# Expert outputs scattered to token order by GpSimd, with the expert loop written out and the last weights split a stage later

## The chip, the core and the metric

The kernel runs on one core of a Trainium2 chip. The metric is the device time of one launch in microseconds (us), lower is better. The core's engines are TensorE (PE; its weight loads are PEld), VectorE (DVE), ScalarE (ACT), GpSimd (POOL) and SyncE (SP), which here only issues DMAs. Each engine runs its own program and they wait for each other by semaphores.

## What is computed

Two layers on 4096 tokens (64 sequences of 64) of width 128. Each layer is a cross attention and a mixture of experts, each behind a layer norm and added to the running x. What the change touches is the first mixture of experts and the place where its result is added:

```python
scores = jax.nn.softmax(xf @ gate_w.T + gate_b, axis=-1)
top_w, top_idx = lax.top_k(scores, K)                    # K = 2 of E = 8
top_w = top_w / (top_w.sum(-1, keepdims=True) + 1e-20)
...
h = jax.nn.silu((xf @ gw.T + gb) * (xf @ uw.T + ub))     # F = 408
return (acc + w[:, None] * (h @ dw.T + db), None)
...
x = x + _L0_ffn_ref(_layernorm(x, axis=-1), ...)
x = x + _L1_xattn_ref(ctx_1024, ctx_1024, _layernorm(x, axis=-1), ...)
x = x + _L1_ffn_ref(_layernorm(x, axis=-1), L1_ffn_gate_w, L1_ffn_w1, L1_ffn_w2)
```

## The kernel before

The kernel is a row of stages, written by hand for each engine; at the end of each stage all engines meet at a barrier. In order: `front` (first attention), `route0`, `experts0` (first mixture of experts), `attend1` (second attention), `route1`, `experts1` (second mixture of experts). Tokens are handled as 32 tiles of 128 rows, or as 8 groups (`GROUPS`) of 4 tiles (512 tokens). Matrix products of the experts are done in bf16 with each float32 operand cut into a high and a low half, three products for one.

**route0.** Class `Scores` norms the tokens, transposes them, and makes the gate scores, group by group. It also writes the normed rows in halves to memory (`rows_dram`). Into this loop, by `between`, TensorE and ScalarE put work on the experts' weights: each of 24 pieces (3 matrices of 8 experts) is turned by TensorE (`turn`), its high half copied by ScalarE (`high`), subtracted by TensorE (`cut`), its low half copied by ScalarE (`low`). Pieces 0 to 5 (`EARLY` = 6) lie in the loop, 6 to 11 before the counting matmuls (`COUNTED` = 12), 12 to 19 before the inversion (`NAMED` = 20), the rest behind it. SyncE loads an expert's three matrices into one of three buffers (`STAGED`) once the expert that was there has been turned. VectorE then picks the two best experts for each token and gives each (token, expert) pair a slot in a list sorted by expert (`T.slot`), padded so that every 256 slots belong to one expert (39 tiles of 256, `SLOT_TILES`). TensorE inverts this map with one-hot matrices (`named`, filled by ScalarE's `rows_named`), which gives `T.source`, the token of each slot. `T.owner` is the expert of each tile.

**experts0.** For each of the 39 tiles GpSimd gathers 256 rows by two indirect DMAs (`gather_rows`, up to 8 tiles ahead), TensorE turns them and multiplies (up, gate, down), ScalarE adds the gate bias and does silu, VectorE does the rest and writes `ys`. SyncE stores `ys` to `ys_dram` in the order of slots, with two buffers. All of it stands in a loop: seven tiles before it, then a body of 16 tiles run twice. At the head of each part every compute engine loads the owners it needs into registers (`owners_from`), each with a check of its bounds. In every fourth tile GpSimd also loads an expert's weights of the second mixture and splits them (`split`, into `T.W1` and `T.W2`).

**attend1.** For each group GpSimd gathers the two expert rows of every token by eight indirect DMAs from `ys_dram` at `T.slot`, VectorE adds them to x with their shares (`combined`), takes the norm's statistics (`sums`), GpSimd takes the root (`root`), VectorE applies it (`apply`, line 161), and the attention of the sequence pairs follows. GpSimd's program is in order: eight gathers of group g, then the root of group g - 1.

## Time and profile before

| | us |
|---|---|
| median of 3 runs | 879.01 (878.8 to 881.46) |
| the profiled execution, its own time | 878.45 |
| its span, first to last instruction | 876.5 |
| PE busy | 664.1 (76%) |
| DVE busy | 622.9 (71%) |
| ACT busy | 532.0 (61%) |
| POOL busy | 363.2 (41%) |

### The profile page before, as it was taken

The numbers are of one execution on the slowest core, as the hardware profiler recorded it, in microseconds if no ns is written. First come the engines' busy times: TensorE is split into PE (matmuls) and PEld (weight loads), VectorE is DVE, ScalarE is ACT, GpSimd is POOL, SyncE is SP. The second block draws the span as 40 slices with busy tenths as digits, with TensorE's granted clock in tenths as the row PEclk, the third lists the DMA queues.
The fourth block names the chain that finished last, engine by engine and source line by source line (L and its number), as shares of the span: only waits on it lengthen the run. The fifth ranks groups of instructions, "written<-read, shape, count | busy, mean of one in ns | idle before, by whom it ended". The sixth has DMA issues, their size and how long they took to land. (4 is left out here: it accounts for less than half of the span.)

```text
span 876.5 us, 24912 instructions
## 1 busy us (share of the span) xinstructions
PE 664.1 (76%) x8097; PEld 567.0 (65%) x8098; DVE 622.9 (71%) x1732; ACT 532.0 (61%) x1065; POOL 363.2 (41%) x427
## 2 busy tenths in 40 slices
PE   5679999999679558699959991277657243999977
PEld 3459999999568448698958990255447121677665
DVE  7957777777585926588838881467758389699987
ACT  4647767767436727588838880154433089888863
POOL 6345555555361048887727104777507000000000
PEclk8879999999758878899979996678995555899999
DMA  7897799983054212342313212222100120000002
GB/s 200 106 118 111 111 112 109 112 109 33 0 142 121 65 46 78 83 111 75 89 37 73 45 32 64 57 72 66 43 1 0 27 76 0 1 0 0 0 26 72
DMA packets 78416, 57.53 MB, mean 66 GB/s; under 512 B 13824, under 2 KB 73632, under 8 KB 78208
## 3 DMA queue, kind: packets, MB, share of 16 engines
q1 hardware_dynamic: 71360, 42.65, 28.3%
q0 software_dynamic: 5824, 13.51, 6.3%
q8 instruction: 47, 0.77, 0.4%
q10 hardware_dynamic: 1152, 0.33, 0.2%
q14 instruction: 33, 0.27, 0.1%
HBM read 26.10 MB, written 9.39 MB: 40 GB/s over the span
## 5 line engine op out<-in xcount | busy, mean ns | idle before, releaser
L914 POOL DMA_INDIRECT part_xs<-rows_dram,part_source x78 | 81.3, 1043 | 84.2 <-DVEq L1181 41.6
L402 POOL TENSOR_TENSOR front_split<-front_probs,front_split 128x512 bf16<-128x512 f32 x64 | 72.9, 1159 | 81.4 <-ACT front_probs L661 81.4
L1337 ACT ACTIVATE experts_gated<-experts_g_ps,build_gb 102x256 f32<-102x256 f32 x156 | 64.9, 467 | 50.8 <-PE experts_g_ps L1309 49.1
L1429 POOL DMA_INDIRECT attend_rows<-ys_dram,build_slot x64 | 64.0, 999 | 68.3 <-POOLq L117 49.8
L1370 DVE SCALAR_TENSOR_TENSOR experts_z<-experts_u_ps,build_ub,experts_gated 102x256 f32<-102x256 f32 x156 | 67.6, 478 | 19.8 <-issue 9.2
L1321 PE MATMUL experts_y_ps<-part_WD,experts_hh 102*128 x936 | 63.0, 221 | 8.6 <-issue 6.7
L1309 PE MATMUL experts_g_ps<-experts_xt,part_WG 128*102 128x256 bf16 x468 | 67.8, 284 | 1.5 <-issue 1.3
L1309 PE MATMUL experts_u_ps<-experts_xt,part_WU 128*102 128x256 bf16 x468 | 66.1, 279 | 0.0
L1321 PEld LDWEIGHTS experts_y_ps<-part_WD,experts_hh 102*128 102x128 bf16 x936 | 56.7, 98 | 13.4 <-issue 10.8
L1362 DVE TENSOR_TENSOR experts_hh<-experts_hidden,experts_hh 102x512 bf16<-102x512 f32 x78 | 57.9, 782 | 3.0 <-ACT experts_hidden L1346 2.9
L658 ACT ACTIVATE front_split<-front_st 128x512 bf16<-128x512 f32 x64 | 38.4, 600 | 28.9 <-PE front_st L522 28.9
L1309 PEld LDWEIGHTS experts_g_ps<-experts_xt,part_WG 128*102 x468 | 53.8, 133 | 2.1 <-issue 1.9
L1309 PEld LDWEIGHTS experts_u_ps<-experts_xt,part_WU 128*102 x468 | 54.5, 130 | 0.1
L1343 ACT ACTIVATE experts_hh<-experts_z 102x512 bf16<-102x512 f32 x78 | 48.9, 627 | 8.6 <-DVE experts_z L1370 7.0
L1892 DVE TENSOR_TENSOR experts_hh<-experts_hidden,experts_hh 128x512 bf16<-128x512 f32 x64 | 44.3, 693 | 10.9 <-ACT experts_hh L1839 10.2
L1785 PE MATMUL experts_banks<-experts_XG,build_W 128*128 (+1 forms) x192 | 46.0, 392 | 5.8 <-DVE experts_XG L1871 5.8
L1828 ACT CAST experts_XG<-experts_banks 128x512 f32 (+1 forms) x16 | 38.3, 2510 | 19.9 <-PE experts_banks L1771 19.8
L651 ACT COPY front_scores<-front_st 128x512 f32<-128x512 f32 x64 | 37.7, 588 | 20.2 <-PE front_st L492 20.1
L1799 PEld LDWEIGHTS experts_banks<-build_W,experts_hh 128*128 128x128 bf16 x768 | 44.5, 98 | 6.7 <-issue 4.3
L1799 PE MATMUL experts_banks<-build_W,experts_hh 128*128 (+1 forms) x768 | 46.6, 219 | 2.3 <-DVE experts_Y L1887 2.3
L1346 ACT ACTIVATE experts_hidden<-experts_z 102x512 f32<-102x512 f32 x78 | 48.1, 617 | 0.0
L492 PE MATMUL front_st<-front_Q,front_Wrel 96*128 96x32 bf16 x1024 | 46.4, 193 | 0.0
(321 smaller groups left out, 1777.1 us busy)
## 6 DMA issues: line engine op xcount, KB each, us to landing
front_K<-front_k_planes SPq DMA_DIRECT2D x96, 128.0 KB, 4.9
front_Q<-front_q_planes SPq DMA_DIRECT2D x96, 64.0 KB, 4.8
ys_dram<-experts_ys SPq DMA_DIRECT2D x39, 128.0 KB
experts_w<-in_L_ffn_w_dram POOLq DMA_DIRECT2D x16, 256.0 KB, 3.6
front_scores<-in_ctx_dram SPq DMA_DIRECT2D x8, 256.0 KB, 4.9
build_X<-in_x_dram SPq DMA_DIRECT2D x8, 256.0 KB, 5.2
rows_dram<-build_XHL SPq DMA_DIRECT2D x8, 256.0 KB, 3.2
attend_cg<-build_ctxT SPq DMA_DIRECT2D x8, 256.0 KB, 2.4
```

Source lines behind the costliest of these rows:

```text
L402: pool.tensor_tensor(by_half(split[w][:, 1, :], part), by_bank(probs[:, part, :]), by_half(split[w][:, 0, :], part), ALU.subtract).then_in ...
L492: last = pe.matmul(by_pair(u, part)[:, :, :, i:i + 2], Wrel[:, (part * SEQ // 2 + i) // 2, :, :].rearrange("r h j -> r (h j)"), q4[:, :, : ...
L914: pool.indirect_dma_start(T.xs[q % AHEAD][:, s, :], None, T.rows_dram[:, :], bass.IndirectOffsetOnAxis(ap=T.source[:, b:b + 1].bitcast(U32 ...
L1309: last = pe.matmul(ps[j][0:R0, c * ST:(c + 1) * ST], one(W[:, wh, ds(e, 1), cc * R0:(cc + 1) * R0]), xt[v][:, xh, :], start=(n == 0), stop ...
L1321: last = pe.matmul(y_ps[u][:, sub, :], hh[u][:, xh, c, sub * P:(sub + 1) * P], one(T.WD[:, wh, ds(e, 1), c * P:(c + 1) * P]), start=(c == ...
L1337: last = act.activation(gated[j][:, c * ST:(c + 1) * ST], g_ps[j][0:R0, c * ST:(c + 1) * ST], ACT.Identity, bias=one(T.gb[:, ds(e, 1), j * ...
L1343: act.activation(hh[v][:, 0, j * HC:(j + 1) * HC, :].rearrange("p c t -> p (c t)"), z[j][:, :], ACT.Silu).then_inc(high, 1)
L1346: act.activation(hidden[j][:, :], z[j][:, :], ACT.Silu).then_inc(silu_ready, 1)
L1362: dve.tensor_tensor(h[:, 1, :], hidden[j][:, :], h[:, 0, :], ALU.subtract).then_inc(low, 1)
L1370: last = dve.scalar_tensor_tensor(z[j][:, c * ST:(c + 1) * ST], u_ps[j][0:R0, c * ST:(c + 1) * ST], one(T.ub[:, ds(e, 1), j * HC + c:j * H ...
L1429: pool.indirect_dma_start(rows[g % 2][:, t, k, :], None, T.ys_dram[:, :], bass.IndirectOffsetOnAxis(ap=T.slot[:, k, g * G + t:g * G + t + ...
L1799: last = pe.matmul(bank[4 + w][:, m * P:(m + 1) * P], hh[w][:, xh, c, m * P:(m + 1) * P], flat2(T.W2[:, wh, ds(ee, 1), c * P:(c + 1) * P]) ...
```

## The change

Three things are changed together.

In route0 the weight pieces leave the score loop (`between` is gone, the loop is the plain one that route1 also uses); 8 pieces stand ahead of the counting matmuls and 12 between them and the inversion. The token number is carried with 128 added, so that an empty slot reads as 0. Besides `T.source` there is `T.dest`, the row of a new table `yt_dram` for each slot: the first choice of token t goes to row 128 + t, the second to row 128 + 4096 + t, and padding slots to spare rows behind.

In experts0 the 39 tiles are written out, with owners loaded 16 at a time and without the check of bounds. GpSimd scatters each half tile of `ys` by an indirect DMA at `T.dest`, three tiles behind the gathers, from six buffers (`KEPT`); SyncE has nothing left to do.

In attend1 SyncE loads plain rows of `yt_dram`, two DMAs per group of 256 KB each, and GpSimd, in place of the gathers, splits the weights of the second mixture, one expert after each root.

The core of the diff:

```diff
@@ -904,7 +893,7 @@
 
 
 STAGED = 3
-EARLY, COUNTED, NAMED = 6, 12, 20
+COUNTED, NAMED = 8, 20
 
 
...
@@ -1004,12 +991,9 @@
                     e = n // 3
                     v = e % STAGED
                     pe.wait_ge(w_in[v], 48 * (e // STAGED + 1))
-                    if n < EARLY + 2:
-                        at_least(pe, w_low, n - 1)
-                    elif n < EARLY + 4:
+                    if n < 2:
                         pe.wait_ge(sc.xt_copied, GROUPS)
-                    else:
-                        pe.wait_ge(w_low, n - 3)
+                    at_least(pe, w_low, n - 3)
...
@@ -1177,8 +1146,13 @@
                 dve.wait_ge(inverted, 1)
                 chain(dve.tensor_copy(source_f[:, :], inv_ps[:, 0:BLOCKS]))
                 chain(dve.tensor_tensor(source_f[:, :], inv_ps[:, BLOCKS:2 * BLOCKS], source_f[:, :], ALU.add))
-                chain(dve.tensor_copy(T.source[:, :], source_f[:, :]))
+                chain(dve.tensor_scalar(token_f[:, :], source_f[:, :], float(-P), None, ALU.add))
+                chain(dve.tensor_copy(T.source[:, :], token_f[:, :]))
+                chain(dve.tensor_scalar(T.source[:, :], T.source[:, :], NT - 1, None, ALU.bitwise_and))
                 dve.sem_inc(source_ready, 1)
+                chain(dve.scalar_tensor_tensor(token_f[:, :], source_f[:, :], 0.0, spare[:, :], ALU.is_equal, ALU.mult))
+                chain(dve.tensor_tensor(source_f[:, :], source_f[:, :], token_f[:, :], ALU.add))
+                chain(dve.tensor_copy(T.dest[:, :], source_f[:, :]))
 
 
...
@@ -1198,18 +1172,12 @@
...
-        ys = [a.sb(f"ys{v}", [P, SUB, D]) for v in range(2)]
+        ys = [a.sb(f"ys{v}", [P, SUB, D]) for v in range(KEPT)]
...
 
-        def owners_from(eng, first, back, count):
+        OWNERS = 16
+
+        def owners_from(eng, first):
 
             _, values = nc.values_load_multi_w_load_instructions(
-                T.owner[0:1, ds(first, count + back)], engines=[eng.engine], min_val=0, max_val=E - 1)
-            return lambda n: values[n + back]
-
-        HEAD, BACK = RING - 1, 3
+                T.owner[0:1, first:min(first + OWNERS, SLOT_TILES)], engines=[eng.engine], min_val=0, max_val=E - 1,
+                skip_runtime_bounds_check_because="an owner counts the experts that begin at or below a tile, less one")
+            return values
...
             def run(eng):
-                def some(first, back, count, start):
-                    owner = owners_from(eng, first, back, count) if experts else None
-                    for n in range(count):
-                        step(start + n, (n if back == 0 else HEAD + n) % RING, lambda ago, n=n: owner(n - ago))
-                some(0, 0, HEAD, 0)
-                with eng.Fori(0, (SLOT_TILES - HEAD) // BODY) as it:
-                    some(it * BODY + (HEAD - BACK), BACK, BODY, it * BODY + HEAD)
-                if experts:
-                    owner = owners_from(eng, SLOT_TILES - BACK, BACK, 0)
-                for n in range(tail):
-                    step(SLOT_TILES + n, (SLOT_TILES + n) % RING, lambda ago, n=n: owner(n - ago))
+                owner = {}
+                for n in range(SLOT_TILES + tail):
+                    if experts and n % OWNERS == 0 and n < SLOT_TILES:
+                        for i, value in enumerate(owners_from(eng, n)):
+                            owner[n + i] = value
+                    step(n, n % RING, lambda ago, n=n: owner[n - ago])
+                    if experts:
+                        owner.pop(n - 2, None)
             return run
...
-            @block.sync
-            def _(sp):
-                def step(q, u, _):
-                    if live(q - LAG):
-                        sp.wait_ge(y_ready, q - LAG + 1)
-                        w = (u - LAG) % 2
-                        sp.dma_start(T.ys_dram[ds((q - LAG) * ST, ST), :].rearrange("(s p) d -> p s d", p=P),
-                                     ys[w][:, :, :]).then_inc(ys_out[w], 16)
-                steps(step, False, LAG)(sp)
-                for v in range(2):
-                    sp.wait_ge(ys_out[v], 16 * ((SLOT_TILES + 1 - v) // 2))
...
+                def scatter(q):
+                    pool.wait_ge(y_ready, q + 1)
+                    for sub in range(SUB):
+                        n = q * SUB + sub
+                        pool.indirect_dma_start(
+                            T.yt_dram[:, :], bass.IndirectOffsetOnAxis(ap=T.dest[:, n:n + 1].bitcast(U32), axis=0),
+                            ys[q % KEPT][:, sub, :], None).then_inc(ys_out[q % KEPT], 16)
+                for q in range(FETCHED, RING):
                     gather_rows(pool, T, q)
-                    if q >= RING and q % 4 == 0:
-                        split(q // 4 - 2)
+                for q in range(SLOT_TILES + LAG):
+                    if q + RING < SLOT_TILES:
+                        pool.wait_ge(xt_done, q + 1)
+                        gather_rows(pool, T, q + RING)
+                    if q >= LAG:
+                        scatter(q - LAG)
+                for v in range(KEPT):
+                    pool.wait_ge(ys_out[v], 16 * SUB * ((SLOT_TILES + KEPT - 1 - v) // KEPT))
 
...
@@ -1375,8 +1325,9 @@
                     if live(p - 2):
                         e = owner(2)
                         dve.wait_ge(y_done, p - 1)
-                        at_least(dve, ys_out[u], 8 * (p - u) - 16)
-                        dve.tensor_tensor(ys[u][:, :, :], y_ps[u][:, :, :],
+                        q = p - 2
+                        at_least(dve, ys_out[q % KEPT], 16 * SUB * (q // KEPT))
+                        dve.tensor_tensor(ys[q % KEPT][:, :, :], y_ps[u][:, :, :],
                                           T.db0[:, ds(e, 1), :].to_broadcast([P, SUB, D]), ALU.add).then_inc(y_ready, 1)
                 steps(step)(dve)
...
@@ -1413,6 +1373,11 @@
                 def body(it):
                     for v in range(2):
                         g = 2 * it + v
+                        at_least(sp, combined, g - 1)
+                        for k in range(TOPK):
+                            sp.dma_start(rows[v][:, :, k, :],
+                                         T.yt_dram[ds(g * GT + P + k * NT, GT), :].rearrange("(t p) d -> p t d", p=P))\
+                                .then_inc(rows_in[v], 16)
                         at_least(sp, v_done, g - 1)
                         at_least(sp, k_done, g - 1)
                         sp.dma_start(cg[v][:, :], T.ctxT[:, ds(g * GT, GT)]).then_inc(cg_in[v], 16)
@@ -1420,18 +1385,25 @@
 
             @block.gpsimd
             def _(pool):
-
-                for g in range(GROUPS + 1):
-                    if g < GROUPS:
-                        at_least(pool, combined, g - 1)
-                        for t in range(G):
-                            for k in range(TOPK):
-                                pool.indirect_dma_start(
-                                    rows[g % 2][:, t, k, :], None, T.ys_dram[:, :],
-                                    bass.IndirectOffsetOnAxis(ap=T.slot[:, k, g * G + t:g * G + t + 1].bitcast(U32), axis=0))\
-                                    .then_inc(rows_in[g % 2], 16)
-                    if g:
-                        ln.root(pool, g - 1, (g - 1) % 2)
...
+                        .then_inc(w_low, 1)
+                load(0)
+                for g in range(GROUPS):
+                    ln.root(pool, g, g % 2)
+                    split(g)
 
```

Three places where the change moves instructions. The first is TensorE in route0, in and after the score loop; `route_s_ps` is written by the gate scores, `route_xt_ps` and `route_ring` by the turns of weight pieces (`route_up`, `route_gp`, `route_down` are the loaded matrices) and the cuts (`route_minus`). Before:

```order
L847 MATMUL route_s_ps<-build_gateT,route_xnT 128x8 x4
L1018 MATMUL route_ring<-build_identF,route_up 128x102 x4
L839 MATMUL route_xt_ps<-build_identF,route_ln_xn 128x128 x4
L847 MATMUL route_s_ps<-build_gateT,route_xnT 128x8 x4
L1018 MATMUL route_ring<-build_identF,route_gp 128x102 x4
L1027 MATMUL route_ring<-part_WU,route_minus 128x408
L839 MATMUL route_xt_ps<-build_identF,route_ln_xn 128x128 x4
L847 MATMUL route_s_ps<-build_gateT,route_xnT 128x8 x4
L1018 MATMUL route_ring<-build_identF,route_down 102x128 x4
L1027 MATMUL route_ring<-part_WG,route_minus 128x408
L839 MATMUL route_xt_ps<-build_identF,route_ln_xn 128x128 x4
L847 MATMUL route_s_ps<-build_gateT,route_xnT 128x8 x4
```

And after the change, where the loop ends and the pieces begin:

```order
L840 MATMUL route_xt_ps<-build_identF,route_ln_xn 128x128 x4
L848 MATMUL route_s_ps<-build_gateT,route_xnT 128x8 x4
L78 REGISTER_ALU
L78 COMPARE_AND_BRANCH
L848 MATMUL route_s_ps<-build_gateT,route_xnT 128x8 x4
L1002 MATMUL route_xt_ps<-build_identF,route_up 128x102 x4
L1002 MATMUL route_xt_ps<-build_identF,route_gp 128x102 x4
L1011 MATMUL route_xt_ps<-part_WU,route_minus 128x408
L1002 MATMUL route_ring<-build_identF,route_down 102x128 x4
L1011 MATMUL route_xt_ps<-part_WG,route_minus 128x408
L1002 MATMUL route_ring<-build_identF,route_up 128x102 x4
```

Turns and cuts of the first pieces stood between the score matmuls and now follow the last of them.

The second place is GpSimd at the head of experts0; `part_xs` holds gathered rows, `experts_w` the loaded weights of the second mixture, `build_W` their halves. Before:

```order
L1264 DMA experts_w<-in_L_ffn_w_dram 128x512
L1265 DMA experts_w<-in_L_ffn_w_dram 128x4x128
L914 DMA part_xs<-rows_dram,part_source 128x256 x14
L1264 DMA experts_w<-in_L_ffn_w_dram 128x512
L1265 DMA experts_w<-in_L_ffn_w_dram 128x4x128
L1272 CAST build_W<-experts_w 128x512
L1273 CAST build_W<-experts_w 128x512
L1275 TENSOR_TENSOR build_W<-experts_w,build_W 128x512
L1276 TENSOR_TENSOR build_W<-experts_w,build_W 128x512
L914 DMA part_xs<-rows_dram,part_source 128x256 x8
L1264 DMA experts_w<-in_L_ffn_w_dram 128x512
```

And after:

```order
L903 DMA part_xs<-rows_dram,part_source 128x256 x20
L1221 DMA yt_dram<-experts_ys,part_dest 18304x128 x2
L903 DMA part_xs<-rows_dram,part_source 128x256 x2
L1221 DMA yt_dram<-experts_ys,part_dest 18304x128 x2
L903 DMA part_xs<-rows_dram,part_source 128x256 x2
L1221 DMA yt_dram<-experts_ys,part_dest 18304x128 x2
L903 DMA part_xs<-rows_dram,part_source 128x256 x2
```

The weight loads and splits are gone from the stage, twenty gathers come in a row (eight of them in the loop), and then a pair of scatters stands behind each pair of gathers.

The third is GpSimd in attend1; `attend_ln_var` and `attend_ln_rstd` are the root. Before:

```order
L1429 DMA attend_rows<-ys_dram,build_slot 128x128 x16
L152 TENSOR_TENSOR attend_ln_var<-attend_ln_mv,build_eps 128x4
L155 TENSOR_TENSOR attend_ln_rstd<-attend_ln_var,build_half 128x4
L1429 DMA attend_rows<-ys_dram,build_slot 128x128 x8
L152 TENSOR_TENSOR attend_ln_var<-attend_ln_mv,build_eps 128x4
L155 TENSOR_TENSOR attend_ln_rstd<-attend_ln_var,build_half 128x4
```

And after:

```order
L1389 DMA attend_w<-in_L_ffn_w_dram 128x512
L1390 DMA attend_w<-in_L_ffn_w_dram 128x4x128
L153 TENSOR_TENSOR attend_ln_var<-attend_ln_mv,build_eps 128x4
L156 TENSOR_TENSOR attend_ln_rstd<-attend_ln_var,build_half 128x4
L1389 DMA attend_w<-in_L_ffn_w_dram 128x512
L1390 DMA attend_w<-in_L_ffn_w_dram 128x4x128
L1397 CAST build_W<-attend_w 128x512
L1398 CAST build_W<-attend_w 128x512
L1400 TENSOR_TENSOR build_W<-attend_w,build_W 128x512
L1401 TENSOR_TENSOR build_W<-attend_w,build_W 128x512
L153 TENSOR_TENSOR attend_ln_var<-attend_ln_mv,build_eps 128x4
L156 TENSOR_TENSOR attend_ln_rstd<-attend_ln_var,build_half 128x4
```

The eight gathers ahead of each root are gone, and the load of the next expert's weights and the split of this one stand behind it.

## Rows read from the trace of the kernel before

**Rows 1.** Busy time by stage: engine busy us (instructions), granted clock, DMA share, GB/s.

```profile
322.00:534.90 212.90, 176.75 (x2028) 170.75 (x2028) 150.94 (x312) 149.38 (x313) 121.01 (x122) 0.92 0.27 69
534.90:654.00 119.10, 64.29 (x352) 48.34 (x352) 64.69 (x248) 42.41 (x113) 73.96 (x80) 0.80 0.18 53
```

**Rows 2.** Timeline of TensorE in experts0: start us, us, what, [idle before].

```profile
363.82 0.60 PE L1296 MATMUL experts_xt_ps<-build_identB,part_xs 128*128 128x128 bf16 x4 [6.91 <-issue]
...
448.96 0.61 PE L1296 MATMUL experts_xt_ps<-build_identB,part_xs 128*128 128x128 bf16 x4 [11.21 <-issue]
```

**Rows 3.** The owner load's line, 350 to 370 us: ns min/median/max.

```profile
L1222 PEldq TENSOR_LOAD <-build_owner x1: 1848/1848/1848, 356.3 to 356.3; - x1
```

**Rows 4.** Timeline of VectorE in experts0, the write of `ys`, four of 39.

```profile
410.22 0.42 DVE L1379 TENSOR_TENSOR experts_ys<-experts_y_ps,build_db 128x256 f32<-128x256 f32 x1 [0.17 <-issue]
415.58 0.42 DVE L1379 TENSOR_TENSOR experts_ys<-experts_y_ps,build_db 128x256 f32<-128x256 f32 x1 [0.63 <-PE experts_y_ps L1321]
419.91 0.43 DVE L1379 TENSOR_TENSOR experts_ys<-experts_y_ps,build_db 128x256 f32<-128x256 f32 x1 [0.24 <-PE experts_y_ps L1321]
...
530.49 0.42 DVE L1379 TENSOR_TENSOR experts_ys<-experts_y_ps,build_db 128x256 f32<-128x256 f32 x1 [2.13 <-PE experts_y_ps L1321]
```

**Rows 5.** Groups by line, 345 to 500 us: busy us, mean ns, idle before.

```profile
L914 POOL DMA_INDIRECT part_xs<-rows_dram,part_source x60 | 63.5, 1059 | 37.4 <-PE experts_xt_ps L1296 23.6 <-issue 13.7
```

**Rows 6.** Gathers of attend1: the group of 549 to 633 us, and one in the timeline.

```profile
L1429 POOL DMA_INDIRECT attend_rows<-ys_dram,build_slot x54 | 54.5, 1009 | 15.8 <-issue 15.8
...
536.86 0.95 POOL L1429 DMA_INDIRECT attend_rows<-ys_dram,build_slot  x1 [0.30 <-issue]
```

**Rows 7.** Timeline of VectorE in attend1: first combining, then three of eight normalisings.

```profile
546.85 2.38 DVE L1553 SCALAR_TENSOR_TENSOR build_X<-attend_rows,build_share,build_X 128x128 f32<-128x128 f32 x8 [15.93 <-DMA attend_rows<-ys_dram,build_slot]
...
556.71 1.26 DVE L161 TENSOR_SCALAR attend_ln_xn<-build_X,attend_ln_mv,attend_ln_rstd 128x128 f32<-128x128 f32 x4 [6.04 <-POOL attend_ln_rstd L155]
...
627.67 1.11 DVE L161 TENSOR_SCALAR attend_ln_xn<-build_X,attend_ln_mv,attend_ln_rstd 128x128 f32 x4 [3.29 <-POOL attend_ln_rstd L155]
...
636.38 1.11 DVE L161 TENSOR_SCALAR attend_ln_xn<-build_X,attend_ln_mv,attend_ln_rstd 128x128 f32<-128x128 f32 x4 [0.40 <-POOL attend_ln_rstd L155]
```

**Rows 8.** Timeline of VectorE: first statistics and last scores, route0 and route1.

```profile
241.96 0.87 DVE L141 BATCH_NORM_STATS2 route_ln_stats<-build_X 128x6 f32<-128x128 f32 x4
...
273.50 0.19 DVE L826 TENSOR_TENSOR route_SC<-route_s_ps,build_gb 128x32 f32<-128x32 f32 x1 [1.74 <-PE route_s_ps L847]
...
655.36 0.87 DVE L141 BATCH_NORM_STATS2 route_ln_stats<-build_X 128x6 f32<-128x128 f32 x4
...
682.61 0.19 DVE L829 COPY route_SC<-route_s_ps 128x32 f32<-128x32 f32 x1 [1.51 <-PE route_s_ps L847]
```

**Rows 9.** Timelines of TensorE and ScalarE in route0: piece 18, naming, inversion.

```profile
291.79 1.14 PE L1018 MATMUL route_ring<-build_identF,route_up 102*128 102x102 f32 x8 [0.71 <-DMA route_down<-in_L_ffn_down_w_dram]
...
295.38 2.38 ACT L1096 ACTIVATE route_named<-build_W,build_iotaP 128x2496 bf16<-128x2496 bf16 x1
...
302.70 2.36 ACT L1096 ACTIVATE route_named<-build_W,build_iotaP 128x2496 bf16<-128x2496 bf16 x1
...
309.23 3.97 PE L1055 MATMUL route_tot_ps<-route_named,build_W 128*128 128x156 bf16 x32 [2.49 <-issue]
```

**Rows 10.** DMA issues of the whole run: count, KB, median us to landing.

```profile
build_X<-in_x_dram SPq DMA_DIRECT2D x8, 256.0 KB, 5.2
...
attend_rows<-ys_dram,build_slot POOLq DMA_INDIRECT x64, 2.5
```

**Rows 11.** Timelines of GpSimd and VectorE around one weight split in experts0.

```profile
426.84 0.59 POOL L1264 DMA_DIRECT2D experts_w<-in_L_ffn_w_dram  x1
...
430.92 1.60 POOL L1276 TENSOR_TENSOR build_W<-experts_w,build_W 128x512 bf16<-128x512 f32 x1
...
429.87 1.64 DVE L1362 TENSOR_TENSOR experts_hh<-experts_hidden,experts_hh 102x512 bf16<-102x512 f32 x1
...
434.34 1.28 DVE L1362 TENSOR_TENSOR experts_hh<-experts_hidden,experts_hh 102x512 bf16<-102x512 f32 x2
```

More of the change, by code:

```diff
@@ L830, in vector, with tensor @@
         groups(dve, step, 4, 3)
-    def tensor(self, pe, between=None):
+    def tensor(self, pe):
         def step(s, v):
@@ L849, in step, with scalar @@
                 last.then_inc(self.s_done, 1)
[L850 to L862 removed]
+        groups(pe, step, 4, 1)
+    def scalar(self, act):
         def body(it):
             for v in range(2):
[L866 to L872 removed]
+                g = 2 * it + v
+                act.wait_ge(self.xt_done, g + 1)
+                at_least(act, self.s_done, g - 1)
+                act.copy(self.xnT[v][:, :], self.xt_ps[v][:, :]).then_inc(self.xt_copied, 1)
+                act.copy(self.T.XHL[:, ds(g * G, G), 0, :], self.ln.xn[v][:, :, :]).then_inc(self.high, 1)
+        rounds(act, GROUPS // 2, body)
 class Chain:
@@ L986, in _ @@
                                  T.XHL[:, g * G:(g + 1) * G, :, :].rearrange("p t a d -> p t (a d)")).then_inc(rows_out, 16)
-                    if g == 6:
-                        load(3)
-                for e in range(4, E):
+                for e in range(STAGED, E):
                     load(e)
@@ L1034, in split @@
                             cut(n - 1)
-                def between(s):
-                    n = s - 3
-                    if n >= 0:
-                        turn(n)
-                    if n >= 1:
-                        cut(n - 1)
-                sc.tensor(pe, between)
-                cut(EARLY - 1)
-                split(EARLY, COUNTED)
+                sc.tensor(pe)
+                split(0, COUNTED)
                 pe.wait_ge(chosen_ready, 1)
@@ L1278, in _ @@
-                load(0)
-                for q in range(FETCHED, SLOT_TILES):
-                    at_least(pool, xt_done, q - RING + 1)
-                    gather_rows(pool, T, q)
-                    if q >= RING and q % 4 == 0:
-                        split(q // 4 - 2)
+                def scatter(q):
[5 more added lines that the diff above has]
+                            ys[q % KEPT][:, sub, :], None).then_inc(ys_out[q % KEPT], 16)
@@ L1392, in attend1, with one @@
         rows = [a.sb(f"rows{v}", [P, G, TOPK, D]) for v in range(2)]
+        w1 = [a.sb(f"w1{v}", [P, F1]) for v in range(2)]
+        w2 = [a.sb(f"w2{v}", [P, C1, P]) for v in range(2)]
+        w_in = [a.sem(f"w_in{v}") for v in range(2)]
+        w_high, w_low = a.sem("w_high"), a.sem("w_low")
+        w1_d = I["L1_ffn_w1"]
+        w2_d = I["L1_ffn_w2"].rearrange("e (c p) d -> e p c d", p=P)
+        def one(ap):
+            return ap.rearrange("p a n -> p (a n)")
         cg, qT, kT, V = ([a.sb(f"{n}{v}", [P, GT]) for v in range(2)] for n in ("cg", "qT", "kT", "V"))
@@ L1556, in step @@
                             dve.wait_ge(done, s + 1)
-                        dve.tensor_copy(ln.scratch[:, 0:1], rows[v][:, 0, 0, 0:1])
+                        dve.tensor_copy(ln.scratch[:, 0:1], T.half[:, 0:1])
                         ln.sums(dve, s, v)
```

90 lines of the change are left out of this document (29 added, 61 removed).

## The prediction, made before the changed kernel was run

> **What bounds the kernel now.** The chain of waits reaches back only to 654 us, where the stage route1 begins: the stages are cut apart by barriers, so each is read by itself. The change touches route0 (240.9 to 322.0), experts0 (322.0 to 534.9) and attend1 (534.9 to 654.0). The busy table of these stretches gives the sizes [rows 1]: experts0 has TensorE busy 176.8 of 212.9 us and GpSimd 121.0, attend1 has no compute engine above 65 of 119.1 us and GpSimd at 74.0.
>
> In experts0 the timeline shows what the table hides: TensorE stands still for 6.91 us where its loop is entered and for 11.21 us where it is taken the second time [rows 2], released by nothing but itself ("issue"). There lie the load of the owner registers, 1.85 us for 19 of them [rows 3], their 38 bounds instructions, and the branch. Between these holes a tile takes 4.33 us (415.58 to 419.91), and 5.36 us (410.22 to 415.58) where GpSimd splits a weight [rows 4]. GpSimd is never the limit there: of its waits 23.6 us are for TensorE, and an indirect DMA costs it 1.059 us and 13.7/48 = 0.285 us ahead of the next, 1.34 together [rows 5].
>
> In attend1 it is the limit. Eight gathers per group at 1.009 + 0.29 us [rows 6] are 10.4 us, and VectorE waits for GpSimd's rstd 3.29 us in the seventh group. In the eighth, with no gather left, it waits 0.40 us and the group took 636.38 - 627.67 = 8.71 us [rows 7]. The first group is gathered at 546.85 and normalised only at 556.71, 6.04 us of that spent waiting for GpSimd, which is busy with the gathers of group 1.
>
> **The change part by part.** Sums are made against the profiled execution: span 876.5, own time 878.45. The median of the runs is 879.0; I add the difference in span to that.
>
> *route0.* Six weight pieces leave the score loop. Its length with them: 241.96 to 273.50, 31.5 us. The same loop without them stands in route1: 655.36 to 682.61, 27.3 us [rows 8]. So scores come 4.3 us earlier. But eight pieces now stand in front of the counting matmuls (six before), all after the scores, so of the 4.3 us VectorE's long chain keeps, as I estimate, 1.5. What is late next is ScalarE. It names the rows only after piece 19, and piece 18 waited for its DMA even before (0.71 us at 291.79). That load is issued when piece 11 has been turned, and the load before it when piece 8 has, now behind the counting; both come some 4.4 us later. So naming starts near 299.9 (before 295.38), and its last part, which began at 302.70, near 307.2 [rows 9]. The second half of TensorE's inversion began at 309.23, 3.97 us long; now both halves run back to back from 307.4, ending near 315.3 at the old pace, 313.5 if the clock rises in between (before 313.2). Three more small VectorE instructions before the source is ready add about 0.4. I take +1.7 us; bounds -3 (VectorE's chain alone decides) and +4. The destinations are formed behind the source, under the four first gathers, and cost nothing; uncovered they would be 0.7.
>
> *experts0, what goes.* The holes at loop entry and second turn: 6.91 + 11.21 = 18.1 us of TensorE, and a small one at the exit. Three straight owner loads of 16 registers come instead, at most 1.85 us each, without bounds instructions. The weight splits leave (one tile in four back from 5.36 to 4.33 us), and SyncE's stores.
>
> *experts0, what comes.* Two scatters per tile on GpSimd's queue, 78 in all. Before shows no scatter. The nearest rows are the gathers of equal packets (512 bytes, 128 rows): 0.95 + 0.30 = 1.25 us undisturbed (the one at 536.86 [rows 6]), 1.34 in this stage. I take 1.34. A tile then needs four, 5.36 us, against TensorE's 4.33. So the limit moves to GpSimd. In numbers, from the stage's start at 322.0: twelve gathers ahead, 16.1 us, 338.1; three more pairs, 346.1; then 28 steps with a pair of gathers and a pair of scatters, 150.1, 496.2. Six result buffers let tile 33 be written when scatter 27 has landed (2.5 us [rows 10]): 498.7. After the last gather GpSimd needs 2.68 us per tile and TensorE's 4.33 decides: five tiles, 520.4 (before 530.49 [rows 4]). TensorE's two owner loads lie in its slack. Behind tile 38 stand its addition 0.42, a scatter pair 2.68, its landing 2.5 and the barrier, about 1.1: attend1 starts at 527.1 instead of 534.9, **-7.8 us**. With 1.25 us the same sum gives 515.9 or -19.0. The upper end is the scatter rival below.
>
> *attend1, first group.* SyncE's first issue came at the stage's start, 534.9; now two row loads of 256 KB stand before it. An equal load of 512-byte rows landed in 5.2 us under the crowd of the start, an indirect one in 2.5 [rows 10]; halfway is 3.9, with 1.1 for two issues 5.0, where the gathers took 11.9 (546.85 - 534.9). From combining to normalising 9.86 - 6.04 = 3.8 us of work and an estimated 1.4 for the root, 5.2. Normalising at +10.2 instead of +21.8: **-11.6 us**.
>
> *attend1, seven groups more.* Before: 636.38 - 556.71 = 79.7 us. The floor is 8.71 per group. On GpSimd the splits now follow each root: 426.84 to 432.52, 5.7 us [rows 11], with about 1.3 for the root 7.0, so GpSimd itself stays under 8.71. But it is no free company: while its subtraction ran, VectorE's hh instruction took 1.64 us; two of them, undisturbed, took 1.28 (0.64 each). I put +1.0 us on each group, 9.7. The granted clock averages 0.80 of 2.4 GHz over the stage [rows 1], so a part of it lies at 1.2 GHz; I put that part at the first three steps, which TensorE then holds, and take 29 us for them. 29 + 4 x 9.7 = 67.8; I take 67.0, since the early groups carry less: **-12.7 us**. Bounds: 62 (no collision) and 85 (below). The tail behind the last normalising keeps its 17.6 us; GpSimd's last split, at most 5.7 us, lies under it.
>
> Row loads on SyncE wait for the combining two groups back and land a whole group ahead. Behind them in SyncE's queue stands only the context load, which waits for group g-2 too: nothing. The DMA engines are busy 18% there.
>
> Sum: +1.7 - 7.8 - 11.6 - 12.7 = -30.4 us, span 846, median 879.0 - 30.4 = **849 us**.
>
> **Rivals.**
> 1. *GpSimd is no limit in experts0 and does not collide in attend1.* At 1.25 us and 8.71 per group: +1.7 - 19.0 - 11.6 - 17.7 = -46.6, 832. For it: the cheap gathers of attend1. Against: the mean in this very stage, and the collision seen. With one of the two, 838 to 843. 22%.
> 2. *The splits block VectorE in attend1.* Splits read SBUF while VectorE combines. If each GpSimd instruction held it up in full (of a split's 5.7 us I reckon 3.6 for the four that read SBUF, the rest being DMA issue and gaps), a group would take 8.7 + 3.6 = 12.3 and the time would be 849 + 7 x 2.6 = 867. Against: one collision in the trace cost 1.0. The Trainium skill (SBUF — State Buffer, "Who interferes with whom") has it that a VectorE instruction with two SBUF inputs and a GpSimd instruction that reads SBUF exclude each other for a whole instruction. The trace's 0.64 to 1.64 agrees for one pair; by the rule the time would be the 867 just worked out. 9%.
> 3. *Scatters dearer.* Each tenth of a us on a scatter costs 56 x 0.1 = 5.6 us, since 28 steps carry two. From 1.34 + 30.4/56 = 1.88 us on the kernel is slower than before. For it: writing rows to scattered DRAM is not in the trace, and GpSimd's queue now waits for results and scratch space in one line. Against: equal descriptors in number and size. 1.6 to 1.85 us (864 to 878) 8%; slower 5%.
> 4. *The straight code brings its own holes* (all of TensorE's 39 tiles is now code that is run once). Against: the first turn of the loop was also new code and showed none. If it were so, half the 18.1 us would come back beyond the slack: 858. 4%.
> 5. Mine, 843 to 857: 50%. The remainder is route0 at its bounds.
>
> **How the numbers follow.** A change under 0.3%, 2.6 us, can't be told from none. Faster are 5, 1, 2, 4 and most of 3: 0.92; same 0.03; slower 0.05. The range takes in rival 1 down to 834 and rival 2 with the cheaper part of 3: 834 to 867. The likeliest case alone is 843 to 857.
>
> **What would show it.** Right: no "issue" hole over 3 us on TensorE in experts0; GpSimd's line of DMAs without waits for TensorE from the twelfth tile on, VectorE's ys waiting for a landed scatter; a tile period of 5.0 to 5.7 us, falling to 4.3 at the last five; first normalising about 10 us after attend1's start; 9 to 10.5 us per group there with VectorE the busiest engine; source ready 1 to 3 us later counted from the score stage's start. Wrong: a scatter above 1.6 us; a tile period at 4.3; groups of attend1 above 11 us; TensorE's clock at half through attend1.

## The result, and the profile of the changed kernel

The changed kernel took 866.93 us (median of 4 runs, 865.31 to 871.79) beside 879.25 us for the kernel before on the same chip: ratio 0.9864, 95% interval 0.982 to 0.9908, so 12 us faster, or 1.4%. The forecast was 849, 30.4 us faster. The direction held and the size did not; the time lies within the stated range by less than 0.1 us. The profiled span fell from 876.5 to 866.1 us.

The busy table by stage comes first, cut at the barriers (columns as in [rows 1]): front's end to route0's end, then experts0 and attend1.

```profile
240.40:318.10 77.70, 56.91 (x378) 53.58 (x378) 57.54 (x186) 42.11 (x99) 22.92 (x28) 0.72 0.32 96
318.10:534.40 216.30, 179.09 (x2028) 169.67 (x2028) 141.90 (x312) 150.37 (x313) 162.24 (x152) 0.93 0.19 48
534.40:645.10 110.70, 65.49 (x352) 50.16 (x352) 81.91 (x248) 42.63 (x113) 51.18 (x64) 0.81 0.30 95
```

Route1 ends at 692.8. The same barriers fell at 241.0, 321.8, 533.4, 654.0 and 701.6 us before (the prediction counted attend1 from its first issue, 534.9, so its stages are up to 1.5 us longer or shorter). Against the forecast:

| stage | before | after | change | forecast |
|---|---|---|---|---|
| front | 241.0 | 240.5 | -0.5 | 0 |
| route0 | 80.8 | 77.6 | -3.2 | +1.7 |
| experts0 | 211.6 | 216.3 | +4.7 | -7.8 |
| attend1 | 120.6 | 110.7 | -9.9 | -24.3 |
| route1, experts1 | 222.4 | 220.8 | -1.6 | 0 |

So experts0 missed by 12.5 us and attend1 by 14.4; route0 (4.9) and the untouched stages (2.1) gave 7.0 back.

**experts0.** Groups by line of GpSimd, 318 to 534 us, answer to [rows 5]. The new line is the scatter:

```profile
L1221 POOL DMA_INDIRECT yt_dram<-experts_ys,part_dest x78 | 87.7, 1124 | 23.8 <-issue 22.6 <-DVE experts_ys L1330 1.2
L903 POOL DMA_INDIRECT part_xs<-rows_dram,part_source x74 | 74.6, 1008 | 24.9 <-issue 18.9 <-PE experts_xt_ps L1246 3.4 <-SPq L1214 2.6
```

With the pause of 0.30 us ahead of each, a scatter costs 1.43 us and a gather 1.31. Behind its first 2.6 us no pause of GpSimd is longer than 0.31 us, those put down to PE and DVE included: it never waits, and it is the limit. The writes of `ys` (VectorE's timeline) answer to [rows 4]: 4.18 us apart until the six buffers are full, then waits for a landed scatter.

```profile
378.93 0.42 DVE L1330 TENSOR_TENSOR experts_ys<-experts_y_ps,build_db 128x256 f32<-128x256 f32 x1
383.22 0.42 DVE L1330 TENSOR_TENSOR experts_ys<-experts_y_ps,build_db 128x256 f32<-128x256 f32 x1 [0.20 <-DMA yt_dram<-experts_ys,part_dest]
389.49 0.42 DVE L1330 TENSOR_TENSOR experts_ys<-experts_y_ps,build_db 128x256 f32<-128x256 f32 x1 [2.28 <-DMA yt_dram<-experts_ys,part_dest]
...
520.39 0.42 DVE L1330 TENSOR_TENSOR experts_ys<-experts_y_ps,build_db 128x256 f32<-128x256 f32 x1 [3.09 <-PE experts_y_ps L1271]
```

Between the last addition and the next stage lie 15.5 us. Two things fill them.
```profile
526.10 0.97 POOL L1221 DMA_INDIRECT yt_dram<-experts_ys,part_dest  x1 [0.30 <-issue]
536.44 0.60 POOL L1389 DMA_DIRECT2D attend_w<-in_L_ffn_w_dram  x1 [9.37 <-POOLq L118]
```

```profile
L1214 POOLq DRAIN  x1: 5612/5612/5612, 528.7 to 528.7; - x1
```

The last scatter had landed by 528.5, when GpSimd's program passed its wait for it. From 528.7 to 534.3 no data moves (DMA share 0.00) and four engines wait for GpSimd's drain, which ends 7.2 us behind the end of the last scatter's instruction. The kernel before has it too: its drain ends at 493.3 us, 7.4 behind GpSimd's last gather, and is hidden under TensorE's last tiles.

**attend1.** VectorE's timeline, answering to [rows 7]: first combining, first normalising, the last.

```profile
540.86 2.31 DVE L1525 SCALAR_TENSOR_TENSOR build_X<-attend_rows,build_share,build_X 128x128 f32<-128x128 f32 x8 [20.04 <-DMA attend_rows<-yt_dram]
546.05 2.55 DVE L162 TENSOR_SCALAR attend_ln_xn<-build_X,attend_ln_mv,attend_ln_rstd 128x128 f32<-128x128 f32 x4 [1.43 <-POOL attend_ln_rstd L156]
...
620.75 3.44 DVE L162 TENSOR_SCALAR attend_ln_xn<-build_X,attend_ln_mv,attend_ln_rstd 128x128 f32<-128x128 f32 x4 [0.42 <-POOL attend_ln_rstd L156]
```

The first normalising stands 10.1 us behind the stage's start (535.92, SyncE's first issue), as forecast. The seven periods take 620.75 - 546.05 = 74.7 us, 10.67 each, where 67.0 was forecast; the tail from the last normalising to the barrier takes 24.3 us instead of 17.6. One thing is odd: the normalising of a group's four tiles took 1.11 us before (1.26 in the first group), now 2.55 and 3.44.

### The profile page after: what moved, and what is told of

Same layout as the page of the kernel before. It is cut to its first block and busy times, and to the rows that moved or that the text cites. A ratio compares the mean times of both kernels' runs of the same rounds, so it can differ in the third digit from the quotient of the medians.

```text
span 866.1 us, 24269 instructions
## 1 busy us (share of the span) xinstructions
PE 666.7 (77%) x8082; PEld 568.6 (66%) x8097; DVE 632.6 (73%) x1737; ACT 532.4 (61%) x1064; POOL 381.6 (44%) x441
## 5 line engine op out<-in xcount | busy, mean ns | idle before, releaser
L903 POOL DMA_INDIRECT part_xs<-rows_dram,part_source x78 | 78.6, 1008 | 69.3 <-DVEq L1152 43.5
L1221 POOL DMA_INDIRECT yt_dram<-experts_ys,part_dest x78 | 87.7, 1124 | 23.8 <-issue 22.6
L1271 PE MATMUL experts_y_ps<-part_WD,experts_hh 102*128 x936 | 66.9, 225 | 20.2 <-issue 18.2
L1320 DVE SCALAR_TENSOR_TENSOR experts_z<-experts_u_ps,build_ub,experts_gated 102x256 f32<-102x256 f32 x156 | 66.5, 477 | 12.3 <-issue 6.0
L1259 PE MATMUL experts_g_ps<-experts_xt,part_WG 128*102 128x256 bf16 x468 | 66.0, 279 | 0.2 <-DVE experts_xt L1306 0.2
L1293 ACT ACTIVATE experts_hh<-experts_z 102x512 bf16<-102x512 f32 x78 | 48.8, 626 | 22.5 <-DVE experts_z L1320 21.4
L1864 DVE TENSOR_TENSOR experts_hh<-experts_hidden,experts_hh 128x512 bf16<-128x512 f32 x64 | 44.3, 692 | 10.9 <-ACT experts_hh L1811 10.5
L1312 DVE TENSOR_TENSOR experts_hh<-experts_hidden,experts_hh 102x512 bf16<-102x512 f32 x78 | 50.3, 683 | 1.6 <-ACT experts_hidden L1296 1.4
L652 ACT COPY front_scores<-front_st 128x512 f32<-128x512 f32 x64 | 37.7, 588 | 20.0 <-PE front_st L493 19.9
L1330 DVE TENSOR_TENSOR experts_ys<-experts_y_ps,build_db 128x256 f32<-128x256 f32 x39 | 16.5, 424 | 43.2 <-DMA yt_dram<-experts_ys,part_dest 36.5
L1757 PE MATMUL experts_banks<-experts_XG,build_W 128*128 (+1 forms) x177 | 42.5, 392 | 6.9 <-DVE experts_XG L1843 6.2
```

The source lines that it names most:

```text
L903: pool.indirect_dma_start(T.xs[q % AHEAD][:, s, :], None, T.rows_dram[:, :], bass.IndirectOffsetOnAxis(ap=T.source[:, b:b + 1].bitcast(U32 ...
L1221: pool.indirect_dma_start(T.yt_dram[:, :], bass.IndirectOffsetOnAxis(ap=T.dest[:, n:n + 1].bitcast(U32), axis=0), ys[q % KEPT][:, sub, :], ...
L1259: last = pe.matmul(ps[j][0:R0, c * ST:(c + 1) * ST], one(W[:, wh, ds(e, 1), cc * R0:(cc + 1) * R0]), xt[v][:, xh, :], start=(n == 0), stop ...
L1271: last = pe.matmul(y_ps[u][:, sub, :], hh[u][:, xh, c, sub * P:(sub + 1) * P], one(T.WD[:, wh, ds(e, 1), c * P:(c + 1) * P]), start=(c == ...
L1293: act.activation(hh[v][:, 0, j * HC:(j + 1) * HC, :].rearrange("p c t -> p (c t)"), z[j][:, :], ACT.Silu).then_inc(high, 1)
L1312: dve.tensor_tensor(h[:, 1, :], hidden[j][:, :], h[:, 0, :], ALU.subtract).then_inc(low, 1)
```

## The experiments

Times are medians; each run had the kernel before beside it (878.2 to 881.3 us). Stage lengths are read between the barriers.

**1. The last split.** The splits move up by one group.

```diff
 load(0)
+split(0)
 for g in range(GROUPS):
     ln.root(pool, g, g % 2)
-    split(g)
+    if g + 1 < E:
+        split(g + 1)
```

> The changed kernel with the eight GpSimd weight splits of attend1 moved up by one group: the first stands ahead of the first root, none behind the last root. In the changed kernel the eighth normalising took 3.44 us instead of 1.11, TensorE then stood still for 3.65 us, its granted clock fell to half, and the tail behind the eighth normalising took 24.3 us against 17.6 before. Theory A (the last split costs the tail, by holding up VectorE and through the pause that the clock answers with half speed): the tail returns to 17 to 19 us, the seven periods stay near 10.7, total 6 us below the changed kernel, about 861. Theory B (the tail is long for another reason, for instance the clock alone): tail within 1 us of 24.3, total unchanged. Either way the first root may come up to 1 us later, since the first split now ends near 545.

Measured: 866.1 us, ratio 0.9832 (0.9788 to 0.9875); this interval overlaps that of the changed kernel, so the two totals are not told apart. In the trace the last normalising is back at 1.12 us and the tail at 642.0 - 622.6 = 19.4 us, 4.9 shorter; the seven periods are 1.9 longer (76.6), and a 3.45 us normalising now stands one group earlier. Theory A holds for the tail, but its 6 us in the total did not come. The tail's last part ran at half the granted clock here too.

**2. No splits in attend1.** Only the roots stay on GpSimd; a part of the second layer's weights is set to zero at the stage's start, the rest holds other numbers, so this kernel's result is wrong and only its time counts.

```diff
-load(0)
+pool.memset(T.W2[:, :, :, :].rearrange("p a e f -> p (a e f)")[:, TOPK * TILES * BLOCKS:], 0.0)
 for g in range(GROUPS):
     ln.root(pool, g, g % 2)
-    split(g)
```

> The changed kernel with attend1's weight loads and splits left out (the second layer's split weights then hold other numbers, and GpSimd sets a part of them to zero at the stage's start). Theory A (the splits collide with VectorE's instructions, at about 2 us per group): periods of 8.7 us instead of 10.67, tail near 17.6, so 7 x 2.0 + 6.7 = 20 us off attend1, total near 846. Theory B (the plain row loads or the clock set the period): periods stay above 10 us, total falls by less than 8 us. VectorE's normalising of four tiles should go from 2.0 to 2.6 us back to 1.1.

Measured: 845.58 us, ratio 0.9609 (0.9562 to 0.9656). Attend1 takes 90.4 us: periods 8.62, tail 19.9. VectorE's groups by line show where the difference sat. First the changed kernel, 536 to 645 us:

```profile
L162 DVE TENSOR_SCALAR attend_ln_xn<-build_X,attend_ln_mv,attend_ln_rstd 128x128 f32<-128x128 f32 (+1 forms) x32 | 19.3, 675 | 6.7 <-POOL attend_ln_rstd L156 6.7
L1507 DVE TENSOR_TENSOR build_X<-build_X,build_bo 128x512 f32<-128x512 f32 (+1 forms) x8 | 10.3, 1288 | 0.3
...
L1517 DVE TENSOR_REDUCE attend_peak<-attend_sm 128x4 f32<-128x512 f32 x8 | 5.5, 686 | 0.3
L1514 DVE TENSOR_TENSOR attend_sm<-attend_s_ps,build_mask 128x512 f32<-128x512 f32 x8 | 5.4, 681 | 3.3 <-PE attend_s_ps L1417 3.3
```

Then the kernel without splits, 533 to 622 us:

```profile
L162 DVE TENSOR_SCALAR attend_ln_xn<-build_X,attend_ln_mv,attend_ln_rstd 128x128 f32<-128x128 f32 (+1 forms) x32 | 8.9, 342 | 6.5 <-POOL attend_ln_rstd L156 6.5
...
L1506 DVE TENSOR_TENSOR build_X<-build_X,build_bo 128x512 f32<-128x512 f32 (+1 forms) x8 | 5.5, 692 | 0.3
L1516 DVE TENSOR_REDUCE attend_peak<-attend_sm 128x4 f32<-128x512 f32 x8 | 5.5, 686 | 0.3
L1513 DVE TENSOR_TENSOR attend_sm<-attend_s_ps,build_mask 128x512 f32<-128x512 f32 x8 | 5.5, 686 | 3.2 <-PE attend_s_ps L1416 3.2
```

Three lines double, the normalising (342 to 675 ns), the addition of `bo` (692 to 1288) and the small scaling `attend_nmax` (170 to 390), 16.9 us together; the reduction and the addition that reads PSUM keep their 0.69 us. That these two were spared is not because GpSimd stood still. In six of the eight groups the PSUM addition ran wholly beside a split, and in three the reduction too, at 0.68 to 0.69 us each. Here is the split behind the fourth root in the changed kernel, from the timelines of GpSimd and VectorE; the scaling behind them took 0.17 us where no split ran:

```profile
580.19 1.48 POOL L1400 TENSOR_TENSOR build_W<-attend_w,build_W 128x512 bf16<-128x512 f32 x1
581.63 1.15 POOL L1401 TENSOR_TENSOR build_W<-attend_w,build_W 128x512 bf16<-128x512 f32 x1
...
580.58 0.68 DVE L1514 TENSOR_TENSOR attend_sm<-attend_s_ps,build_mask 128x512 f32<-128x512 f32 x1
581.29 0.69 DVE L1517 TENSOR_REDUCE attend_peak<-attend_sm 128x4 f32<-128x512 f32 x1
582.01 0.81 DVE L1519 TENSOR_SCALAR attend_nmax<-attend_peak 128x4 f32<-128x4 f32 x1
```

The Trainium skill (SBUF — State Buffer, "Who interferes with whom") states that rule: VectorE contends with a GpSimd instruction that reads SBUF where VectorE's own has two SBUF inputs, and with GpSimd where it enters a mode with two ports, as a scalar operation can; a reduction never does. The trace agrees for each of these five lines.

**3. The stores alone undone.** Written-out experts0 and the new route0 stay; stores, splits and gathers as before.

```diff
+for q in range(SLOT_TILES):
+    sp.wait_ge(y_ready, q + 1)
+    sp.dma_start(T.ys_dram[q * ST:(q + 1) * ST, :].rearrange("(s p) d -> p s d", p=P),
+                 ys[q % KEPT][:, :, :]).then_inc(ys_out[q % KEPT], 16)
...
-scatter(q - LAG)
+if q >= RING and q % 4 == 0:
+    split(q // 4 - 2)
```

> One part of the change alone with route0's: written-out experts and the new order of route0, but SyncE stores the expert outputs as before, the splits stay in experts0 and attend1 gathers as before. Theory A (the loop's 18 us of holes are worth their full length, the scatters cost it again): route0 -3.7, experts0 195 us instead of 212.9, attend1 119 as before, total near 855 and below the changed kernel; the drain of GpSimd in experts0 is hidden as before, so the stage ends 4 to 5 us behind the last ys. Theory B (TensorE's clock is cut when the holes are gone): experts0 200 to 210 us with a lower granted clock, total 860 to 870. Rival of the prediction (straight code has holes of its own): issue gaps over 3 us on TensorE.

Measured: 850.63 us, ratio 0.9662 (0.9619 to 0.9705): 16 us faster than the changed kernel. Experts0 takes 186.5 us, attend1 121.6. GpSimd's drain there ends at 468.9, 7.5 us behind its last gather, hidden; the stage ends 3 us behind the last `ys`. Theory A, with a larger gain: 25 us and not 18. TensorE shows no hole like those of [rows 2].

**4. No gather in route0** (`FETCHED = 0`).

> The changed kernel with no gather issued in route0 (four were); they become the first of experts0. Theory A (a GpSimd that has issued gathers needs about 5.3 us more at the stage's end, seen as its drain in the trace of both kernels, and route0's end waits for that): experts0's first gather starts near 313 to 314 instead of 318.8, GpSimd's drain in route0 falls to about 1.3 us, TensorE's first transpose comes 1 to 3 us sooner, and the total falls by 0 to 3 us since GpSimd's own count of gathers hardly moves. Theory B (route0's end waits for the data to land): experts0's first gather stays near 318.

Measured: 868.87 us, ratio 0.9844 (0.979 to 0.9898), no difference from the changed kernel. The drains at route0's end, first the changed kernel's, then this one's:

```profile
L956 POOLq DRAIN  x1: 5297/5297/5297, 312.6 to 312.6; - x1
```

```profile
L956 POOLq DRAIN  x1: 41/41/41, 310.7 to 310.7; - x1
```

The record of 5.3 us must not be read as 5.3 us of pure drain: it starts while the four gathers still run (311.19 to 316.18) and ends 1.7 us behind them. With no gather it is 0.04 us, and the stage is 2.1 us shorter (75.7 against 77.6 to 78.9 in the other kernels with this order, so 2 to 3). Theory A is right that the gathers hold up the stage's end; its 5.3 us after it were 1.7. What it says of the start fell: the first gather came at 316.09, and experts0 grew to 220.9 us, since four gathers now stand in front of its first tile.

**5. The splits elsewhere.** In experts0, where GpSimd is the limit, SyncE loads, ScalarE casts and VectorE subtracts.

```diff
+act.copy(T.W1[:, 0, e, :], w1[e % 2][:, :]).then_inc(w_high, 1)
+act.copy(T.W2[:, 0, e, :], one(w2[e % 2][:, :, :])).then_inc(w_high, 1)
...
+dve.wait_ge(w_high, 2 * e + 2)
+dve.tensor_tensor(T.W1[:, 1, e, :], w1[e % 2][:, :], T.W1[:, 0, e, :], ALU.subtract).then_inc(w_low, 1)
```

> The changed kernel with the eight weight splits done inside experts0 by engines that have slack there: SyncE loads, ScalarE casts, VectorE subtracts; GpSimd and attend1 carry none. Theory A (the splits' price in attend1 is their meeting with VectorE, and in a stage bound by GpSimd's DMAs another engine does them for nothing): attend1 falls from 110.7 to about 90.4 us as with the splits left out, experts0 stays at 214 to 216 us, total near 846. Theory B (the same work costs as much wherever it stands): experts0 grows by 15 us or more and the total stays near 862 to 867.

Measured: 848.29 us (847.91 to 848.89), ratio 0.9651 (0.9612 to 0.969). Experts0 216.5 us, attend1 88.6: the work costs no time there, theory A.

**6 to 8. Around the plain stores.** Run 6 moves run 3's splits to attend1 on SyncE, ScalarE and VectorE; run 7 is run 6 without gathers in route0; run 8 is the kernel before with experts0 written out alone (with the six buffers, which no write of `ys` waited for, before or here), SyncE storing.

> Written-out experts, new route0, plain stores and gathers in attend1, as in the run with plain stores, but the splits move from GpSimd in experts0 to attend1, done there by SyncE, ScalarE and VectorE. In experts0 eight tile periods of about 5 to 5.5 us in place of 4.19 should go, near 8 us in all, so 178 to 180 us instead of 186.5. In attend1 GpSimd's gathers set 11.8 us per group and VectorE waits 3.3 us of it, so the 1.3 us of subtracting should be hidden: 121 to 123 us. Total 842 to 844 against 850.6. Rival: GpSimd's gathers or its root are held up by VectorE's subtracts (attend1 126 to 130), total unchanged; or TensorE's clock falls in experts0 with the last pauses gone (periods above 4.3), total 850 to 855.

> The kernel of the run before in this call, with no gather in route0. In a kernel whose experts0 is not bound by GpSimd, the 5.3 us drain of GpSimd at route0's end is worth what TensorE's first transpose comes sooner. Theory A: the first ys comes 1.5 to 3 us sooner, total 2 us lower. Theory B (the gathers start as late as before): no difference.

> The kernel before with only experts0 written out (owner numbers loaded in three pieces without bounds instructions, six result buffers and plain stores by SyncE), old order of route0. It parts what the plain-stores run mixes. Theory A (route0's new order is worth 3 us, the unrolling 25): route0 80.8 us as before, experts0 186 to 188 us, total near 853 to 855. Theory B (route0's length is the same in both orders, and the difference lies elsewhere): route0 77.5 to 78.5 us and total as with plain stores, 850.6.

Measured: 852.35 us (0.9702, 0.9661 to 0.9742), 853.86 (0.9705, 0.9658 to 0.9752), 854.31 (0.9753, 0.9689 to 0.9817). Run 6: experts0 178.8 as expected, but attend1 129.7. That is the rival's figure; half of it was another wait, VectorE's for ScalarE's casts (runs 9 to 12). Run 7: route0 2.8 shorter, experts0 3.6 longer; the gathers ahead are worth their drain. Run 8: route0 80.6 us, so the new order is worth 2 to 3 us, and experts0 185.8: writing it out gives 25.8 us by itself.

That is more than the 18.1 us of holes in [rows 2]. Across the two holes the writes of `ys` lay 13.16 and 17.46 us apart in the kernel before, against 4.2 now, so the holes cost 22 us of progress: TensorE also ran its first matmuls behind them slower (six in 1.49 us at 364.21, 0.82 at 370.03; granted clock 0.56 from 364 to 368). Another 3.4 us were won ahead of the first `ys`. The larger part of a hole is the bounds checks: behind the register load of 1.85 us, TensorE's queue spent 358.2 to 363.5 us on 19 of them.

**9 to 12. Splits on VectorE, late enough.** Runs 9 and 10 let ScalarE and VectorE work on older groups, 9 with plain stores, 10 in the changed kernel; in 11 and 12 VectorE's subtraction comes one group later still.

> The plain-stores kernel with the splits in attend1 on SyncE, ScalarE and VectorE, each a group later than in the earlier try: ScalarE casts the weights of group g-1 and VectorE subtracts those of g-2. There VectorE had waited 1.0 and 2.1 us for ScalarE's cast in the two groups looked at. Theory A (that wait alone made attend1 129.7 us instead of 121.6): attend1 returns to 121 to 123 us, experts0 stays at 179, total about 844. Theory B (the added 1.4 us on VectorE delays the combining, so GpSimd's next gathers): attend1 stays at 127 to 130, total 850 to 852.

> The changed kernel with attend1's splits on ScalarE (cast) and VectorE (subtract) instead of GpSimd, in the late form of the run before in this call. VectorE then has 1.37 us more work per group, and no GpSimd instruction of a split beside it. Theory A (meeting GpSimd costs VectorE 2.0 us per group, more than doing the subtraction itself): periods of 10.0 us against 10.67 on GpSimd and 8.63 without splits, the normalising of four tiles at 1.11 us, attend1 near 101 us against 110.7, total near 858. Theory B (it is the added work and not the meeting): periods of 10.7 us or more, total 866.

> As the late plain run, but VectorE subtracts the weights of group g-3 (there g-2). In the late run VectorE still waited for ScalarE's cast, since ScalarE's step g-1 runs beside VectorE's step g: the lag of one was none. With one more group between them the cast is long done. Theory A (the wait for the cast alone): attend1 121 to 124 us instead of 129.9, total about 846. Theory B (the subtraction's 1.4 us on VectorE delays the combining and so the next gathers): attend1 stays near 130, total 852.

> The changed kernel with attend1's splits on ScalarE and VectorE, VectorE's subtraction one group later than in the earlier try, where VectorE waited 18.2 us in all for ScalarE's cast and the periods were 10.7 to 12.8 us. Theory A (meeting GpSimd costs VectorE 2.0 us a group, more than the 1.4 us of doing the subtraction itself): periods near 10.0 us, normalising at 1.11 us, attend1 about 101 us, total 857 to 859. Theory B (the added work costs as much): periods 10.7 us or more, total 865.

Measured: 853.06 us (0.9684), 867.55 (0.9859), 849.47 (0.9652, 0.9602 to 0.9701), 853.29 (0.9691, 0.9641 to 0.9741). Runs 9 and 10 were badly built: VectorE still stood at the cast, 22.5 us over the eight groups of run 10, so they tell nothing of the theories. Run 12 does: periods of (607.45 - 543.76) / 7 = 9.10 us, attend1 94.9, normalising 1.11. That is theory A, and better than its 10.0 us. The same eight splits cost attend1 20.3 us beside VectorE on GpSimd (110.7 - 90.4) and 4.5 us (94.9 - 90.4) on VectorE itself, with the casts on ScalarE and the loads on SyncE. Run 11: attend1 125.6, between its theories; of run 6's 8 us, 4 were the wait for the casts and 4 stay with the added work.

Of the kernels with right results runs 5, 11 and 3 were the fastest, 848 to 851 us; their intervals do not part them.

## Why the prediction was right and wrong

**Right.** The holes of the loop are gone, no hole in TensorE of the kind in [rows 2]. GpSimd became experts0's limit (rival 1 fell), the last tiles came 4.3 us apart on average, the first normalising at +10.1 us, the floor of 8.71 us per group (8.62 in run 2). That the time lies in the range is luck: no rival that the range was built on came out.

**experts0, 12.5 us short.** GpSimd never waits, so its own line of instructions is the sum, and three terms of it failed. (a) "A tile then needs four, 5.36 us": the 28 steps with a pair of gathers and a pair of scatters took 155.2 us, 5.54 each, and not 150.1. In them a gather cost 1.31 us and a scatter 1.46, where I put 1.34 for both: +5.1. (b) "After the last gather GpSimd needs 2.68 us per tile and TensorE's 4.33 decides" was wrong by its own numbers: behind the last step eleven tiles' scatters were left, 29.5 us, against TensorE's five tiles. GpSimd would have ended at 496.2 + 29.5 = 525.7 and not at 523.5: +2.2. (The 22 scatters took 29.6.) (c) "The barrier, about 1.1": from the scatters' landing to attend1's start it took 7.4 us, 5.6 of it GpSimd's drain: +6.3. The landing itself was 1.1 cheaper. 5.1 + 2.2 + 6.3 - 1.1 = 12.5. [Rows 7] could not warn of the drain, but the trace of before could: in the same stage it ended 7.4 us behind GpSimd's last gather. (The rival's -19.0 at 1.25 us should read -19.7 by the same sum.)

**attend1, 14.4 us short.** (d) "I put +1.0 us on each group" was half: run 2 gives (74.7 - 60.4) / 7 = 2.04 us. One collision in [rows 11] was taken for the whole meeting, where four GpSimd instructions meet three lines that double.
Rival 2's 867 equals the time, but by luck. Its mechanism, that the two engines exclude each other, is what run 2 and the overlaps show; its price was not, with periods of 12.3 us that were 10.67, and the rest of the time came from terms it did not have.

**route0, the sign.** I had the naming start 4.4 us late, behind a load. It started at 295.58 us (295.38 in [rows 9]); TensorE waited 0.28 us for that load and not longer. The inversion in one piece then took 5.88 us for 64 matmuls and ended at 309.0, where the second half alone had begun at 309.23. The load was never the brake. VectorE was, which fills the other part of `named`: it ended that at 309.13 us before, 0.1 ahead of the second half, and now at 306.46. So both halves run in one piece, and the second at the full clock (1.00 from 306 to 309, against 0.59 from 309 to 313 before). I gave VectorE's chain 1.5 us; it kept 2.7. The clock's part is not the change's: in run 12, with the same order, it stayed at 0.52 from 306 to 309 and route0 took 78.7 us.

## What to carry over

Price a change by what its parts would give alone: here writing the loop out was worth 25.8 us, and the scatters that came with it cost 29.8 in the same stage, although the weight splits had left it (216.3 against run 3's 186.5), of which attend1 gave 10.9 back. Work moved "under" another engine is not hidden if the two share access to SBUF; try it on the engine that it disturbs, or in a stage that another engine limits. Where a stage ends at a barrier, look for the engine whose queue drains last, and count what is still in its queue when the others are done.

## What was not expected of the hardware

GpSimd's queue takes time to drain at the end of a stage in which it issued DMAs. Counted from the end of its last instruction to the end of the drain, it took 0.03 to 0.12 us where it had issued none (front, route1, attend1 of runs 2, 5, 10 and 12), 1.3 to 1.4 us behind sixteen plain loads, 1.7 to 1.8 behind four gathers, 5.3 behind 64 gathers, and 6.1 to 8.2 in experts0, with 74 to 156 indirect DMAs. It is no wait for data: in attend1 of the kernel before the drain ended at 641.6 us, when the last gather was 15 us old and VectorE had used its rows. Why it takes so long is open. The length in the drain's own row is something else, since the row can start while earlier instructions still run: 15.4 us in run 3, during 8 of which GpSimd still worked.

A pause of 3.65 us in TensorE was followed by the half clock: eight matmuls of `attend_y` took 1.92 us at 626.87, where the same eight took 1.06 before.
